# A bidirectional Mamba-2 layer: dt projected from the block's input and scaled afterwards, and another order of the last group's work

**Profile.** One profiled execution on the slowest core, in us unless ns is written; L12 is line 12 of the kernel. 1 busy time (PEld: TensorE's weight loads), 2 busy tenths in 40 slices (PEclk: granted clock), 3 DMA queues, 4 the chain that ended last, 5 costly groups with the idle time before them and its releaser, 6 DMA issues.

```text
span 2606.3 us, 64766 instructions
## 1 busy us (share of the span) xinstructions
PE 2079.3 (80%) x27334; PEld 1058.6 (41%) x27334; DVE 1645.5 (63%) x2291; ACT 1687.4 (65%) x2761; POOL 1003.4 (38%) x794
## 2 busy tenths in 40 slices
PE   3267777676767489979979979958997997997995
PEld 3122222222222145535535535524553553553553
DVE  2578878788888765565555555556555555555553
ACT  1166667676766457757757766755775775776674
POOL 0034444444444425415505515522551550551452
PEclk7578888888888799989989998978999998998897
DMA  4000000000000021022012111102102201211111
GB/s 151 0 0 1 0 0 1 1 1 1 1 1 0 0 61 39 17 62 47 19 53 46 29 50 41 37 13 62 37 17 62 46 20 53 46 29 37 42 37 33
DMA packets 95538, 77.78 MB, mean 30 GB/s; under 512 B 65936, under 2 KB 74128, under 8 KB 94736
## 3 DMA queue, kind: packets, MB, share of 16 engines
q1 hardware_dynamic: 91984, 73.25, 11.2%
q10 hardware_dynamic: 3264, 0.39, 0.1%
HBM read 26.95 MB, written 11.53 MB: 15 GB/s over the span
## 4 chain that ended last, share of the span: by engine, by line
PE 61%; DVE 18%; ACT 11%; issue 7%; POOL 1%; DMA 1%; ACTq 0%; DVEq 0%; SPq 0%; POOLq 0%
PE bank L561 11%; PE bank L624 9%; PE bank L593 7%; PE bank L636 5%; DVE Z L1166 5%; PE bank L574 5%; PE bank L537 4%; PE bank L642 4%; PE bank L584 3%; PE bank L489 2%; DVE SS L1158 2%; ACT bank L886 1%; DVE XP L1268 1%; POOL Y L937 1%; PE bank L448 1%
## 5 line engine op out<-in xcount | busy, mean ns | idle before, releaser
L962 POOL TENSOR_TENSOR SQ<-O,SQ 128x512 f32<-128x512 f32 x336 | 430.6, 1283 | 367.9 <-ACT O L882 316.5
L937 POOL TENSOR_TENSOR Y<-Z 128x512 f32<-128x512 f32 x256 | 330.8, 1292 | 529.5 <-DVE Z L1166 296.2
L962 POOL TENSOR_TENSOR SQ<-SQ 128x512 f32<-128x512 f32 x176 | 224.0, 1273 | 646.5 <-DVE SQ L1342 338.6
L882 ACT ACTIVATE O<-bank 128x512 f32<-128x512 f32 x336 | 200.9, 598 | 210.8 <-PE bank L593 205.0
L1166 DVE TENSOR_TENSOR_SCAN Z<-bank,SS 128x512 f32<-128x512 f32 x256 | 310.9, 1215 | 0.5
L593 PE MATMUL bank<-SS,work 32*128 32x512 bf16 x1024 | 216.6, 401 | 110.4 <-DMA work<-decays_kept 48.3
L489 PE MATMUL bank<-Y,constants 128*128 128x512 f32 x512 | 295.1, 661 | 6.7 <-DVE bank L1174 5.0
L561 PE MATMUL bank<-folded_weights,work 128*64 128x128 f32 x4096 | 293.9, 289 | 0.0
L624 PE MATMUL bank<-folded_weights,work 128*32 128x64 f32 x8192 | 286.6, 230 | 0.0
L1388 DVE TENSOR_TENSOR bank<-bank,constants 128x512 f32<-128x512 f32 x192 | 133.7, 696 | 234.8 <-PE bank L593 234.8
L624 PE MATMUL bank<-SQ,work 128*32 128x64 f32 x8192 | 275.7, 224 | 0.0
(11 more groups left out here) (255 smaller groups left out, 3470.0 us busy)
## 6 DMA issues: line engine op xcount, KB each, us to landing
work<-XP SPq DMA_DIRECT2D x256, 134.0 KB, 2.4
decays_kept<-extra SPq DMA_DIRECT2D x24, 384.0 KB, 2.3
SS<-decays_kept SPq DMA_DIRECT2D x256, 24.0 KB
block_weights<-callw SPq DMA_DIRECT2D x8, 735.0 KB, 4.2
work<-decays_kept SPq DMA_DIRECT2D x240, 24.0 KB
Z<-state_sel SPq DMA_DIRECT2D x1, 2048.0 KB, 13.1
out<-O SPq DMA_DIRECT2D x2, 1024.0 KB, 8.5
constants<-consts SPq DMA_DIRECT2D x1, 1379.5 KB, 6.2
```

Of the source, the lines that this page charges most:

```text
L882: A(DK[u % 3], bank[u % 3], ACT.Exp, scale=-1.0).then_inc(sg("decay_ready"), 1)
L937: g.tensor_tensor(hc[t_ % 4], hs[t_ % 4], c_copy[t_ % 4], ALU.mult).then_inc(sg("s1_hc"), 1)
L962: g.tensor_tensor(MM[u % 3].rearrange("p (h l) -> p h l", l=L), DK[u % 3].rearrange("p (h l) -> p h l", l=L), GM[(u // 8) % 2][:, 64 * (u ...
```

**Timings so far.**

- median of three runs: 2607.57 us
- the profiled execution: 2608.12 us, its span 2606.3 us
- PE busy: 2079.3 us (80%)
- VectorE (DVE) busy: 1645.5 us (63%)
- ScalarE (ACT) busy: 1687.4 us (65%)
- GpSimd (POOL) busy: 1003.4 us (38%)
- mean granted TensorE clock: 0.884 of full speed
- one call, here the second: starts at 1117.0 us; its first decay matmul at 1154.7 us
- the chain that ended last, by engine: PE 61%, DVE 18%, ACT 11%, issue 7%

**Task.**

```python
def _rmsnorm(x, w, eps=1e-06):
    return x * jax.lax.rsqrt(jnp.mean(x * x, -1, keepdims=True) + eps) * w

def _mamba2(x, Win, Wconv, bconv, dt_bias, A_log, D, gn_w, Wout):     # x is _rmsnorm(y, norm_w)
    zxbcdt = x @ Win
    z = zxbcdt[..., :DIN]
    xBC = jax.nn.silu(_causal_conv(zxbcdt[..., DIN:DIN + CONVDIM], Wconv, bconv))
    ...
    dt = jax.nn.softplus(zxbcdt[..., -NHEADS:] + dt_bias)
    A = -jnp.exp(A_log)
    y = _ssd(xh, dt, A, Bm, Cm) + rev(_ssd(rev(xh), rev(dt), A, rev(Bm), rev(Cm)))
    y = y + D[None, None, :, None] * xh
    y = _rmsnorm(y.reshape(b, l, DIN) * jax.nn.silu(z), gn_w)
    return y @ Wout
```

**Modification.** The dt weights are multiplied by the norm's weight beforehand (in fold piece 0). At the start of a call TensorE projects dt from Y itself, into bank 2, and then averages the squares, all eight groups into bank 3; both sets of products go round the four column tiles. ScalarE makes the factor in one piece, and VectorE multiplies the dt product by it. VectorE normalises groups 0 to 3 at once, and groups 4 to 7 between and behind the splits of the decays. TensorE makes the first eight z products, waits until all eight groups are normalised, does the first B/C and x products and then the last eight z products; ScalarE copies those last eight after the first tanh of x. The weights of the next call are folded inside the loop, two pieces at a time, at tau 15 to 40. Group 7's output product goes to bank 6 and no longer waits for the logarithm: it is issued before its norm product. Gating, squares, logarithm, scaling and adding of the last group are listed at earlier tau, and the loops end five steps sooner.

```diff
-        wide = [2, 3, 4, 5, 6, 7, 0, 1]
+        wide = [4, 5, 7, 0, 1, 6, 3, 2]
-        z_banks = [4, 5, 7, 0, 1]
+        z_banks = [4, 5, 7, 0, 4, 5, 7, 0, 4, 5, 7, 4, 5, 7, 4, 5]
-        LAST, FIRST = L + 11, -9
+        LAST, FIRST = L + 6, -9
+        def out_bank(g):
+            return 7 if g < NGROUP - 1 else 6
 # TensorE, head
-                for g in range(NGROUP):
-                    pe.wait_ge(sg(f"squared{g % 2}"), c * 4 + g // 2 + 1)
-                    j = 32 * (g % 4)
-                    last = mm(bank[g // 4][j:j + 32, :], C("mean2"), SQ[:, BANK * g:BANK * g + BANK], start=True,
-                              stop=True, tile_position=(0, j), skip_group_check=True)
...
+                order8 = (0, 2, 4, 6, 1, 3, 5, 7)
+                for g in order8:
+                    j, x_ = 32 * (g // 2), g % 2
+                    mm(bank[2][j:j + 32, :], weights_dt(c)[:, 16 - 16 * x_:48 - 16 * x_], group_of(Y3, d, g),
+                       start=(x_ == 0), stop=(x_ == 1), tile_position=(0, j), skip_group_check=True)
+                for g in order8:
+                    j, x_ = 32 * (g // 2), g % 2
+                    pe.wait_ge(sg(f"squared{x_}"), c * 4 + g // 2 + 1)
+                    last = mm(bank[3][j:j + 32, :], C("means")[:, 16 - 16 * x_:48 - 16 * x_],
+                              SQ[:, BANK * g:BANK * g + BANK], start=(x_ == 0), stop=(x_ == 1),
+                              tile_position=(0, j), skip_group_check=True)
+                last.then_inc(sg("norm_ms"), 1)
...
-                for g in range(4):
-                    pe.wait_ge(sg("normed"), c * NCHUNK + 2 * g + 2)
-                    for x_ in range(2):
-                        last = mm(bank[2][32 * g:32 * g + 32, :], W("wdt")[:, 16 - 16 * x_:48 - 16 * x_],
-                                  xn_group(2 * g + x_), start=(x_ == 0), stop=(x_ == 1), tile_position=(0, 32 * g),
-                                  skip_group_check=True)
-                last.then_inc(sg("dt_psum"), 1)
-                for i in range(10):
+                for i in range(8):
                     z(i)
...
+                pe.wait_ge(sg("normed"), c * NCHUNK + NCHUNK)
                 project_bc(0)
                 project_x(0, 0)
                 project_x(0, 1)
-                for i in range(10, 16):
+                for i in range(8, 16):
                     z(i)
 # TensorE, output products
-                    pe.wait_ge(sg("gate_log"), c * 8 + g + 1)
+                    if g < NGROUP - 1:
+                        pe.wait_ge(sg("gate_log"), c * 8 + g + 1)
+                    pe.wait_ge(sg("gated"), c * 16 + 2 * g + 2)
-                        last = mm(bank[7], wog[hd], Z2[:, TOK * hd + BANK * g:TOK * hd + BANK * g + BANK],
+                        last = mm(bank[out_bank(g)], wog[hd], Z2[:, TOK * hd + BANK * g:TOK * hd + BANK * g + BANK],
 # VectorE
+                dve.wait_ge(sg("norm_scale"), c + 1)
+                v.tensor_tensor(DT, bank[2], token_scale, ALU.mult).then_inc(sg("dt_added"), 1)
+                v.tensor_scalar(biased, DT, W("bdt"), None, ALU.add).then_inc(sg("dt_biased"), 1)
+                for g in range(4):
+                    normalise(g)
...
                 take_high("C")
+                normalise(4)
                 take_mid("C")
+                for g in range(5, NGROUP):
+                    normalise(g)
...
-                    if -5 <= tau < -1:
-                        fold_ahead((3, 4, 5, 7)[tau + 5])
+                    if 15 <= tau < 47 and (tau + 1) % 8 < 2:
+                        fold_ahead((tau - 15) // 8 * 2 + (tau + 1) % 8)
```

More of the change, by code:

```diff
@@ L38 @@
 CONST_COLS = [("ident", 128), ("mean64", 128), ("pair", 128), ("ssum", 128), ("diag2", 64), ("toward", 64), ("stack", 64),
-              ("restart", 512), ("dec_rhs", 512), ("dec_lhs", 128), ("thirds", 3), ("mean2", 32), ("widen", 128), ("two", 1), ("mask16", 16), ("maskbc", 16), ("ones", 128), ("eps6", 1), ("eps6x4", 1), ("eps5", 1),
+              ("restart", 512), ("dec_rhs", 512), ("dec_lhs", 128), ("thirds", 3), ("means", 48), ("pick0", 128), ("pick1", 128), ("two", 1), ("mask16", 16), ("maskbc", 16), ("ones", 128), ("eps6", 1), ("eps6x4", 1), ("eps5", 1),
               ("interp", 512), ("wy", 64)]
@@ L99, in program @@
         raws = [sb(f"block_weights{i}", width(CALL_COLS)) for i in range(2)]
-        FW2 = [sb(f"folded_weights{i}", 1856) for i in range(2)]
+        FW2 = [sb(f"folded_weights{i}", 1904) for i in range(2)]
         small = sb("small", 64)
@@ L148, in program @@
         DK = [SQ[:, 3584:4096], O[:, 2048:2560], O[:, 2560:3072]]
-        scale2 = [O[:, 512 * i:512 * i + 512] for i in range(2)]
-        wide = [2, 3, 4, 5, 6, 7, 0, 1]
+        wide = [4, 5, 7, 0, 1, 6, 3, 2]
         DT, dte, dtr, dty = (O[:, 512 * i:512 * i + 512] for i in range(4))
@@ L154, in program @@
         dM, rest_M, rest_G, rest_C = (SQ[:, 2048 + 512 * i:2560 + 512 * i] for i in range(4))
+        token_scale, biased = dC, dL
         source, left_over = {"M": dM, "G": dG, "C": dC}, {"M": rest_M, "G": rest_G, "C": rest_C}
-        z_banks = [4, 5, 7, 0, 1]
+        z_banks = [4, 5, 7, 0, 4, 5, 7, 0, 4, 5, 7, 4, 5, 7, 4, 5]
         def folded(c):
@@ L167, in folded, with weights_dt @@
                     small[:, 56 + c % 2:57 + c % 2])
+        def weights_dt(c):
+            return FW2[c % 2][:, 1856:1904]
         ones_b = FW2[0][:, 1536:1600].bitcast(BF16)
@@ L207, in rounds, with every @@
                 mod_post(m)
-        def every(tau, period, offset, count):
+        def every(tau, period, offset, count, last=None):
+            if last is not None and tau == last:
+                return count - 1
             i, r = divmod(tau - offset, period)
-            return i if r == 0 and 0 <= i < count else None
-        LAST, FIRST = L + 11, -9
+            return i if r == 0 and 0 <= i < count - (last is not None) else None
+        LAST, FIRST = L + 6, -9
         def kept_rows(name, g, b):
@@ L514, in W @@
                     return raw[:, a:b]
-                for g in range(NGROUP):
-                    pe.wait_ge(sg(f"squared{g % 2}"), c * 4 + g // 2 + 1)
-                    j = 32 * (g % 4)
-                    last = mm(bank[g // 4][j:j + 32, :], C("mean2"), SQ[:, BANK * g:BANK * g + BANK], start=True,
-                              stop=True, tile_position=(0, j), skip_group_check=True)
-                    if g % 4 == 3:
-                        last.then_inc(sg("norm_ms"), 1)
-                for g in range(NGROUP):
[L523 to L527, removed]
+                (wxa, wxb), wbc, wog, Dhalf, bias_x, _, _, _ = folded(c)
@@ new lines, in call @@
+                pe.wait_ge(sg("folded"), c + 1)
+                pe.wait_ge(sg("y_ready"), y_value(m, n, d))
+                order8 = (0, 2, 4, 6, 1, 3, 5, 7)
[9 more added lines that the diff above has]
+                              tile_position=(0, j), skip_group_check=True)
@@ L528, in call @@
+                last.then_inc(sg("norm_ms"), 1)
+                pe.wait_ge(sg("norm_scale"), c + 1)
+                for g in range(NGROUP):
+                    if wide[g] == 2:
+                        pe.wait_ge(sg("dt_added"), c + 1)
+                    j = 32 * (g // 2)
+                    mm(bank[wide[g]], C(f"pick{g % 2}")[j:j + 32, :], token_scale[j:j + 32, :], start=True, stop=True,
                        tile_position=(j, 0)).then_inc(sg("norm_wide"), 1)
                 pe.wait_ge(sg(f"block_weights_loaded{d}"), (m * 2 + n) * 16 + 16)
-                (wxa, wxb), wbc, wog, Dhalf, bias_x, _, _, _ = folded(c)
@@ L533, in z @@
                 def z(i):
-                    if i >= 5:
-                        pe.wait_ge(sg("z_copied"), c * 16 + (i - 4))
-                    mm(bank[z_banks[i % 5]], W(f"wz{i % 2}"), xn_group(i // 2), start=True, stop=True).then_inc(
-                        sg("z_psum"), 1)
-                for g in range(4):
-                    pe.wait_ge(sg("normed"), c * NCHUNK + 2 * g + 2)
-                    for x_ in range(2):
-                        last = mm(bank[2][32 * g:32 * g + 32, :], W("wdt")[:, 16 - 16 * x_:48 - 16 * x_],
-                                  xn_group(2 * g + x_), start=(x_ == 0), stop=(x_ == 1), tile_position=(0, 32 * g),
-                                  skip_group_check=True)
@@ L546, in call @@
-                last.then_inc(sg("dt_psum"), 1)
-                for i in range(10):
+                    pe.wait_ge(sg("normed"), c * NCHUNK + max(i // 2 + 1, min(i + 1, 4)))
+                    earlier = [w for w in range(i) if z_banks[w] == z_banks[i]]
+                    if earlier:
+                        pe.wait_ge(sg("z_copied"), c * 16 + earlier[-1] + 1)
+                    mm(bank[z_banks[i]], W(f"wz{i % 2}"), xn_group(i // 2), start=True, stop=True).then_inc(
+                        sg("z_psum"), 1)
@@ L548, in call @@
+                for i in range(8):
                     z(i)
-                pe.wait_ge(sg("folded"), c + 1)
```

(83 more changed lines are left out.)

**Forecast.** The prediction took the loop as bound by TensorE and hardly touched. Per call: tail -2.0, head +2.3, folding +0.3, about +0.5 us; times eight, +4 us, giving 2610 us, between 2586 and 2634 in 8 of 10 cases.

**After the run.** The kernel now needs 1.4% less time.

The kernel after takes 2575.16 us, the median of four runs (2574.5 to 2576.38), against 2607.69 us of the kernel before: the ratio is 0.9859 (95% interval 0.984 to 0.9877), 32.5 us less. The prediction said 2610 us, with a range from 2586 to 2634 us.

A forecast was written before the change was run, and what follows sets the result against it.

The forecast's parts named there:

- the head: Start of a call to first decay matmul: softplus 6 us earlier, but TensorE idles 10 us for groups 4 to 7; +2.3 us.
- the tail: End of a call: the last output product leaves the chain by running before the logarithm; 2.0 us less a call.
- The loop of a call is bound by TensorE and hardly touched: Loop of each call: TensorE sets its length, and the change acts on what lies between two loops.
- coming out of its wait at half clock: Head of the new kernel, after TensorE idles 10 us: 1.7 us added for a lowered clock.
- Folding inside the loop: Inside the loop: folding there was charged +0.3 us a call.
- The other side: Head: clock holds while TensorE waits, spread products finish at 1121; call 3 us shorter, 2584 us; over 0.5% faster given 0.3.

**Why the prediction was wrong.**

The main cause of the measured outcome: the change moved TensorE's long wait in the head away from the start of the loop, so that the loop starts at the full clock. Before, TensorE idled 6 us between the last z product and the first decay matmul, waiting for the decays to come back from DRAM; the granted clock fell from 1.0 to 0.5, and of the 64.6 us from first decay matmul to first y product (the first output of the quadratic form), summed over eight calls, 62.6 ran at 0.5. With the kernel before left as it was but for six extra products in that wait, the clock stayed at 1.0, the time from first decay matmul to first y product fell from 64.6 to 39.9 us in eight calls, and the kernel's ratio was 0.9875. With the whole change that time is 36.9 us, 27.7 us less, where the sum over all stages is 33.2 us less; the head (from the start of a call to the first decay matmul, +19.7 us) and the tail (behind the last y product, -21.7 us) nearly cancel. Seen by what was changed, the gain has two parts: with the tail put back as it was, the kernel with the new head stood at 0.9939, and the new tail alone in the kernel before gave 0.9893. The tail is thus as large a part of the net gain, but the prediction had it right to 0.7 us a call; what it missed is the start of the loop.

Point by point:

- "The loop of a call is bound by TensorE and hardly touched" is the step that failed. Its start is bound by TensorE, but the prediction took the first decay matmul for the end of what the change acts on. It compared two start times, 1154.69 us before and an estimated 1156.4 us after, as if what follows them took equally long. It did not: 8.1 us a call before, 4.6 us after.
- The clock was seen and counted on one side only. The prediction charged the new kernel 1.7 us a call for coming out of its wait at half clock, and gave the old kernel nothing back for the wait that the change removes. The rows to see it were in the same chain of waits of the kernel before: sixteen x matmuls took 1.91 us at 1158.1, just behind the first decay matmul, and 1.02 us at 1167.1.
- The head, predicted 2.3 us longer a call, became 2.5 us longer: softplus starts 6.2 us earlier, as forecast, and TensorE waits for the last normalised groups (forecast 10 us, measured 10.6, and 12.2 in row calls). That the wait costs a clock was right: with eleven extra products in it the heads are 17.0 us shorter in sum, 2.1 us a call, against 1.7 us forecast. Of the new head's +19.7 us this is nearly all; at the full clock the new head is within 3 us in sum as long as the old one (318.3 and 315.6 us).
- The tail, predicted 2.0 us shorter a call, became 2.7 us shorter (2.2 to 2.6 in seven calls, 4.8 in the fourth, where the clock had fallen before), yet not for the reason given. The prediction took group 7's output product, 2.0 us, off the path by issuing it before the logarithm. Putting the last output product behind the logarithm again, in the new order, lengthened the tail by 0.65 us a call, since with the product early the exponential (0.64 us) is on the path and the norm product starts later; that the size of 2 us came near is luck. The new order with the product still in its old place is worth 2.1 us: the last gating no longer stands behind the scaling of group 6 on VectorE, and the last norm product behind that.
- Folding inside the loop, charged at 0.3 us a call, cost nothing that the runs can show: moved alone in the kernel before it gave 0.9996 (0.9981 to 1.001). At the full clock the folds at the loop start would have stood on the path; the kernel with six extra products in the wait shows them there, and the 3.0 us by which its loop starts are longer than those of the kernel after fit them. That last step is read from the chain, not tested by itself.
- The other side, as the prediction named it, was a clock that does not fall in the new wait. It fell (0.5 from 1136 to 1146 us in the second call), and the time came out low all the same, for a cause that the prediction did not name.

The Trainium skill, page "TensorE: Matmul & The Clock Gate", section "HAM oscillation — how this bites in real kernels", describes a loop in which TensorE waits for a transfer in each turn, is throttled, and starts the next turn cold. The trace agrees: the kernel before pays it once a call, behind its 6 us wait for the decays, and the kernel after once a call at another place. By that section the engine stays warm where its work far outlasts the wait; the two kernels whose wait was filled with extra products, of which 0.8 and 1.1 us were left in the second call, show the clock at 1.00 throughout the stretch.

What stays open: the loops between first and last y product differ by up to 9 us between the profiled executions of kernels whose loops are nearly alike (1174.6 to 1184.0 us). The granted clock goes with most of it: in the kernel before three loops took 149.5 to 150.3 us, with 15.3 to 17.2 us of each at 0.5, and the other five 146.4 to 147.4 us, with 10.2 to 10.8 us; in those three the low clock of the loop start reached 3.5 to 5.1 us past the first y product. It is not all: with group 7's output product put back behind the logarithm, the eight loops spent 81.9 us at 0.5 and took 1182.7 us, and with the new tail alone 79.5 us at 0.5 and 1174.6 us. No run here shows where those 8 us come from, nor why the clock stays low longer in some calls.

**What to carry to other kernels.**

When a change moves a wait of TensorE, price both ends: what follows the new wait runs at the lower clock, and what followed the old one no longer does. Look up the same matmuls twice, just behind the wait and later; where they take 1.91 and 1.02 us, a start time is not yet an end time, so carry the comparison on to a mark where both kernels run alike. It follows, though no run here tried it, that a wait best stands ahead of little TensorE work or of work with slack behind it. Where the wait can't be removed, products that nobody reads may pay in it: they gave 1.25% in one kernel here and 0.7% in the other. And ask what the wait waits for: here the chain of waits puts 2.33 us of the 6 to the DMA, and the rest to what ScalarE did ahead of issuing it.

**What the runs showed of the hardware.**

Extra work made the kernel faster. Six fp32 products of 128x512 (5.31 us) into a bank that nobody read, in a wait of 6 us, held the granted clock at 1.00 where it had been at 0.50 for the first 8 us of the loop; the kernel's ratio was 0.9875. Eleven of them (9.60 us) in a wait of 10.6 us did the same for the kernel after, from 0.9859 to 0.9786.

The waits of 6 us cost the clock in every call: the loop start of the kernel before took 7.5 to 8.3 us in all eight, where 4.6 were measured at the full clock. A wait of some 3 us, between the last product of a tail and the first of the next call, did so at times: in the kernel before the clock fell in the first microseconds of the second call, and stayed at 1.00 over those of the third and the fourth; with the shorter tail of the kernel after it was at 0.50 there in all seven later calls. No long wait is needed either: in every call of all eight kernels the clock falls again near the end of the loop. In the second call of the kernel before it was at 0.50 from 1299.3 to 1309.6 us, after TensorE had been busy for 2.2 of the 5 us up to 1300, in pieces with pauses of 0.6 us and one of 1.6 us between them. No run tried to fill these. The calls of one trace also differ by where it falls: with the tail put back, tails of the same instructions took 10.8 to 14.1 us.
